# Products that nobody reads, in the waits of TensorE of a four-layer tower

## What was changed

A helper `hold(j, n)` issues `n` products of the identity with itself into the first 128 columns of bank `j` of sequence 0; nothing waits for them and nothing reads them. It is called at thirteen places of a pass, each ahead of a wait, with 3 to 34 products, 180 in all. In the turning of the queries of the first layer two waits change places, so that the products stand between them. The penalties of the graph attention, counts of `allow` times `hot`, go to columns 256 to 383 of bank 2 instead of columns 0 to 127 of bank 3.

```diff
-            def features(name, src, width=D):
+            def hold(j, n):
+                for _ in range(n):
+                    mm(bank(0, j)[:, 0:P], ident, ident)
+
+            def features(name, src, width=D, rest=0, busy=0):
                 n = TURN[name]
+                hold(rest, busy)
                 for c in CH:
                     pe.wait_ge(rows_ready, nth(n, c))
...
             with pe.Fori(0, PASSES) as i:
+                hold(1, 20)
                 for c in CH:
                     pe.wait_ge(hotT_ready, c + 1)
...
-                            mm(bank(c, 3)[:, t * D:(t + 1) * D], allow[:, j, t * P:(t + 1) * P], hot[c][:, j, :],
+                            mm(bank(c, 2)[:, T + t * D:T + (t + 1) * D], allow[:, j, t * P:(t + 1) * P], hot[c][:, j, :],
...
                     last.then_inc(a0_scores, 1)
+                hold(3, 14)
...
-                features("L0_ffn_in", xn)
+                features("L0_ffn_in", xn, busy=22)
                 project(TURN["L0_ffn_in"], xT, wide("L0_gate"))
+                hold(3, 18)
                 for x in range(17):
...
                 def turn_q(t, c):
-                    pe.wait_ge(q_roped, nth(t, c))
                     if t == 0:
                         pe.wait_ge(qk_ready, nth(0, c))
                     else:
                         pe.wait_ge(qT_ready, nth(0, c))
+                    if c == 0:
+                        hold(3, 12 if t else 3)
+                    pe.wait_ge(q_roped, nth(t, c))
...
-                features("L1_ffn_in", xn)
+                features("L1_ffn_in", xn, rest=3, busy=7)
-                features("L2_attn_in", xn)
+                features("L2_attn_in", xn, busy=7)
-                features("L2_ffn_in", [xd[c][:].rearrange("p t a d -> p t (a d)") for c in CH], P)
+                features("L2_ffn_in", [xd[c][:].rearrange("p t a d -> p t (a d)") for c in CH], P, busy=11)
...
+                hold(0, 4)
                 for c in CH:
                     pe.wait_ge(f2_hot, c + 1)
...
-                features("L3_attn_in", xn)
+                features("L3_attn_in", xn, rest=3, busy=34)
-                features("L3_qkv_in", xc)
+                features("L3_qkv_in", xc, busy=22)
-                features("L3_moe_in", xc)
+                features("L3_moe_in", xc, busy=6)
...
 (VectorE)
-                    v.tensor_tensor(sm[c][:], sm[c][:], bcast_mid(tv(bank(c, 3)[:, 0:P]), 8),
+                    v.tensor_tensor(sm[c][:], sm[c][:], bcast_mid(tv(bank(c, 2)[:, T:T + P]), 8),
```

## What the kernel has to compute

```python
h = tok(x)                                   # a small network per token, then 64 features
h = h + graph_attn(layernorm(h), edges)      # L0: 8 heads, masked by a graph of 16384 edges
h = h + lattice(layernorm(h))                # L0: 64 experts, top 6, softmax weights
h = h + window_attn(layernorm(h))            # L1: 16 query heads, 1 kv head, window of 128
h = h + one_of_32(layernorm(h))              # L1: argmax router, relu, relu
h = h + latent_attn(layernorm(h))            # L2: causal, one head
h = h + capacity_moe(layernorm(h))           # L2: 8 experts, capacity by running counts
h = h + attn(layernorm(h))                   # L3: one head, full
h = h + block(layernorm(h))                  # L3: causal attention, 4 heads, then 8 experts, top 2
```

## Where the time went without the edit

| | before |
|---|---|
| median of three runs | 1546.51 us |
| profiled execution | 1552.27 us |
| its span | 1550.3 us |
| mean granted TensorE clock | 0.791 |
| TensorE busy | 1209.5 us, 78% |
| VectorE busy | 833.7 us, 54% |
| ScalarE busy | 543.0 us, 35% |
| chain that ended last | PE 65%, DVE 24%, issue 4% |

### Its profile

How to read it: one execution, slowest core, us unless ns; L and a number is a source line. 1 busy time by engine, 2 the same in 40 slices (tenths; PEclk the granted TensorE clock), 3 DMA queues, 4 the chain that set the end, 5 groups by cost and what they waited for, 6 DMA issues and landing times.

```text
span 1550.3 us, 20177 instructions
## 1 busy us (share of the span) xinstructions
PE 1209.5 (78%) x7305; PEld 931.9 (60%) x7305; DVE 833.7 (54%) x2968; ACT 543.0 (35%) x1427; POOL 161.6 (10%) x159
## 2 busy tenths in 40 slices
PE   2767879885886969877786769977797787988588
PEld 2546569653764749744665648854575665965376
DVE  5865586324355588343363668434354658632435
ACT  0012268211431439321432428520342226821143
POOL 1000140001000050000000032000100014000100
PEclk9866889865696989957687889977578689986569
DMA  6000000000000000000000000000000000000000
GB/s 168 1 1 1 1 1 1 1 1 0 1 2 1 1 0 1 1 1 0 1 1 2 2 0 1 1 0 1 1 1 2 1 1 1 1 1 1 0 1 14
DMA packets 3607, 8.39 MB, mean 5 GB/s; under 512 B 2658, under 2 KB 2979, under 8 KB 3180
## 3 DMA queue, kind: packets, MB, share of 16 engines
q1 hardware_dynamic: 3500, 7.02, 1.8%
HBM read 6.50 MB, written 0.52 MB: 5 GB/s over the span
## 4 chain that ended last, share of the span: by engine, by line
PE 65%; DVE 24%; issue 4%; POOL 3%; ACT 3%; DMA 1%; DVEq 0%; SPq 0%; POOLq 0%
PE ps L360 49%; PE ps L364 16%; POOL rstd L317 3%; DVE sm L1487 2%; ACT pr L812 2%; DVE parts L1060 1%; DVE qT L1491 1%; DVE mx L1167 1%; DVE att L1491 1%; DVE att L1280 1%; DVE qT L975 1%; DVE xn L1096 1%; DMA pack_early<-in_early 1%; DVE qT L973 1%; DVE kk L1299 1%
## 5 line engine op out<-in xcount | busy, mean ns | idle before, releaser
L360 PE MATMUL ps<-pack_late,xT 128*128 128x340 f32 (+6 forms) x608 | 200.3, 494 | 4.5 <-DVE sm L1282 4.3
L317 POOL TENSOR_TENSOR rstd<-st,half 128x2 f32<-128x2 f32 x96 | 68.4, 729 | 1232.8 <-DVE st L1067 1073.1
L360 PEld LDWEIGHTS ps<-pack_late,xT 128*128 128x128 f32 (+1 forms) x608 | 130.8, 264 | 72.5 <-issue 34.5
L812 ACT ACTIVATE pr<-zb,nb,exs 128x128 f32<-128x128 f32 (+1 forms) x256 | 136.9, 537 | 31.7 <-DVE nb L1173 31.7
L787 ACT ACTIVATE xT<-ps 64x256 f32<-64x256 f32 (+1 forms) x80 | 30.3, 378 | 333.3 <-PE ps L364 333.1
L360 PE MATMUL ps<-vv,prT 128*128 128x64 f32 x880 | 117.4, 289 | 0.0
L360 PEld LDWEIGHTS ps<-vv,prT 128*128 128x128 f32 x880 | 115.3, 210 | 0.2
L364 PE MATMUL ps<-pack_early,xn 128*64 128x128 f32 x80 | 25.4, 421 | 103.6 <-DVE xn L1096 103.1
L360 PE MATMUL ps<-kT,qT 128*128 128x128 f32 (+1 forms) x512 | 101.2, 344 | 4.6 <-DVE nb L1173 4.5
L1255 DVE TENSOR_TENSOR zb<-xn,prob 128x512 f32<-128x512 f32 x128 | 82.1, 688 | 38.8 <-PE ps L364 38.4
L364 PE MATMUL ps<-pack_early,pr 128*128 128x128 f32 x536 | 88.8, 300 | 16.5 <-ACT pr L812 13.7
(11 more groups left out here) (273 smaller groups left out, 2215.6 us busy)
## 6 DMA issues: line engine op xcount, KB each, us to landing
pack_late<-in_late SPq DMA_DIRECT2D x1, 2752.0 KB
pack_late<-in_late SPq DMA_DIRECT2D x1, 1116.5 KB
pack_early<-in_early SPq DMA_DIRECT2D x1, 704.5 KB
pack_early<-in_early SPq DMA_DIRECT2D x1, 544.0 KB
att<-in_ids SPq DMA_DIRECT2D x1, 512.0 KB
tower_out<-pack_early SPq DMA_DIRECT2D x1, 512.0 KB, 3.8
vecs<-in_vecs SPq DMA_DIRECT2D x1, 224.0 KB
pack_late<-in_late SPq DMA_DIRECT2D x1, 186.9 KB
```

What stands on the lines that cost most here:

```text
L317: nc.gpsimd.tensor_tensor(rstd[c][:, 0:2], st[c][:, 2, 0:2], half[:, 0:1].to_broadcast([P, 2]), ALU.pow).then_inc(rstd_ready, 1)
L360: return nc.tensor.matmul(o, l, r, start=start, stop=stop, **k)
L812: last = a(pr[c][:, x:x + wd], src, ACT.Exp, bias=nb[c][:, 2 * t + e:2 * t + e + 1], scale=scale(s, c, e, t), accum_out=rs[c][:, s % 2, 2 ...
```

## On the chip

Change in run time: -3.3%.

The changed kernel takes 1497.2 us (median of four runs, 1495.8 to 1498.69) against 1547.84 us for the kernel before in the same runs: a ratio of 0.9672, 95% interval 0.9653 to 0.9691, so about 51 us less. The span of the profiled execution is 1493.8 us, the mean granted clock 0.901 instead of 0.791.

The account below looks back on a forecast made before the run. TensorE was taken to set the time, with 65% of the chain that ended last, slowed by a low clock. 1546 us less 106 for the clock plus 25 for overruns gave 1465 us, range 1415 to 1525 us.

Parts of the forecast that it names:

- products that outlast their wait: Loss where added products run longer than the idle time they fill, delaying ready work: 25 us taken off the gain.
- The cause: Across TensorE's waits: the low granted clock follows idle stretches, and work behind each wait runs at about half speed.
- The bank move costs nothing: In the graph attention: putting the penalties into bank 2 instead of bank 3 adds no time.
- The share of the clock: TensorE's work on the path: half of at most 212 us counted as gained by a higher clock, about 106 us.
- the ceiling: TensorE's work on the path: about 1008 us at mean clock 0.79, about 796 us at full clock, 212 us at most.
- a condition: Start of a pass: if TensorE's loop returns as late as VectorE's, twenty products delay ready work, about 5 us a pass.
- they fit only while the clock is up: Groups of twenty-two products: 5.7 us at full clock against a wait of 5.9 us; 0.52 us per product at low clock.
- The wait without products: Ahead of the first layer's window attention: it gets no products, so its part of the 212 us stays out of reach.
- The way to a slower kernel: All passes: products at low clock cost 94 us against some 51 us of waits, about 1718 us; chance of slower 0.09.

## Review

### Why the prediction was right on the side and 30 us too high on the gain

The prediction said that low clock follows TensorE's idle stretches, that products in the waits lift it, and that this gives 106 us, less 25 us for products that outlast their wait: 1465 us. Measured were 1497.2 us, inside the range of 1415 to 1525 us, with 51 us gained instead of 81.

**The cause was right.** The added products raise TensorE's clock, and that alone makes the kernel faster. With the products left out and the rest of the change kept, the kernel took 1544.03 us, 0.9996 of the time before, at a clock of 0.797; with them 1497.2 us at 0.901. With one group of 34 products alone, ahead of the last layer's attention, it took 1530.97 us against 1545.03 us for the kernel before in the same runs, and the first matmuls with 256 columns behind that group took 1.08 us instead of 1.97 us. The Trainium skill, page "TensorE: Matmul & The Clock Gate", section "What's actually happening", puts it so: "the default state is throttled, and activity releases the throttle." The trace agrees: the clock was 0.50 behind an 8.5 us wait, and 0.92 when products filled that wait.

**"The bank move costs nothing" was right:** with the products left out and the penalties still in the other bank, the kernel took the time of before (ratio 0.9996).

**The share of the clock was right; what it was worth came out lower, by estimate.** The prediction set the ceiling at 212 us, what TensorE's work on the path would save at full clock, and took half of it as won: 106 us. The mean clock did win about half of what it lacked: 0.791 rose to 0.901, 0.110 of 0.209. TensorE's own work became some 125 us shorter, or 115 us against the run with the products left out (1199.7 us busy), but not all of it reached the end: with 51 us measured and an estimated 40 us of delay by the products, some 91 us did. By this count the term was 15 us too high. Followed along the chain that ended last, both terms are larger: TensorE's other work there fell from 1006 to 870 us, the products take 109 us of it, and the other engines' part and the pauses fell by 29 us. Shown is the sum, 51 us instead of 81; no run sets its two terms apart.

**The cost of products that outlast their wait was mis-sized: 25 us foretold, about 40 us by the trace.** The 40 us are the time by which the products push the awaited work back behind its rows, added up over all groups. Of them 25.6 us lie at the start of a pass, which the prediction named as a condition, and the condition held: TensorE's loop comes back as late as VectorE's, so twenty products stood ahead of rows that were ready at 441.60 us, and the first real product began at 448.08. Foretold were 5 us a pass; the trace shows 6.3 to 6.6 us. Left out, the twenty products gave 10.1 us back (1487.09 us), not 25.6 us, since the first score product is then slow again, 3.78 us instead of 1.98, and later stages lose or win by where the low clock falls. Two groups of 22 products begin while the clock is down, take 7.0 to 7.8 us (22 products that begin at full clock took 5.2 us), and put 0.8 to 1.6 us on their stage: the prediction said that they fit only while the clock is up, and the clock was not.

**The wait without products was counted as a part of the ceiling out of reach; filled, it gave nothing in all.** It is the one ahead of the first layer's window attention. With 22 products put there, the clock behind it was 1.00 in every pass (0.61 in pass two without them), and the stage 0.9 to 2.2 us shorter, by pass; the kernel took 1499.6 us all the same, as later stages met the low clock at other places. In pass four the last experts began at 0.57 in that run and at 0.74 in the changed kernel, with the same work right ahead of them. The Trainium skill, page "TensorE: Matmul & The Clock Gate", section "What's actually happening", calls the monitor's window free-running, not reset when the kernel starts. The two clocks agree with that and do not prove it.

**The way to a slower kernel, products at the low clock throughout, did not come about:** in the trace after, the products cost 0.24 us each in a group at full clock (14 in 3.39 us), and 0.48 us in one at the low clock (seven in 3.36 us); 28 of the 52 groups ran wholly at full clock.

### What to carry to other kernels

Where a matmul engine's records of one form show two durations, and the granted clock is low behind waits, products that nobody reads, put in the long waits, can pay without any change to the work: here 51 us of 1548 for 720 products. Size each group by the wait and by the product's time at the clock with which the group begins, and look in the trace at when the awaited rows are ready; a wait that is the loop's own branch can't be filled from behind it, and twenty products there pushed the work back by 6.3 to 6.6 us a pass. Judge a group by the time of the whole kernel: here one more group won its stage 0.9 to 2.2 us a pass and the kernel nothing, as later stages met the low clock.

### What was not expected of the hardware

At the end of a pass TensorE stood 5.30 us with no releaser, longer than VectorE's 3.58 us, and nearly as long as the longest wait for rows that is left, 5.8 us. Its branch back to the top of the loop took 3.4 to 3.9 us, and the one out of the loop 0.08 us.

One kernel had different clocks in the same stage from pass to pass: the start of the last experts stood at 0.74 in pass one and at 0.57 in pass two.

```profile
390.00:410.00 20.00, 18.45 (x78) 14.18 (x78) 11.57 (x70) 5.19 (x18) 1.36 (x2) 0.74 0.00 1
741.50:761.50 20.00, 19.38 (x70) 14.85 (x70) 10.48 (x65) 4.31 (x15) 1.36 (x2) 0.57 0.00 1
```

These two windows are of the changed kernel, columns as above, and begin 8.7 us ahead of the same transposes: 78 records of TensorE in 20 us at the higher clock, 70 at the lower. The passes differ in time, too: in the kernel before, the second to the fourth took 357.8, 358.1 and 357.9 us, in the changed one 350.0, 343.8 and 346.5 us. The third layer's experts are a part of it: 22.6 us in pass three and 26.7 to 27.5 us in the others. So what a pass gains depends on where the low stretches fall, and no run sets that.
